# One turned context per batch for both layers, in two buffers of 128 rows, with the key and value biases added in ScalarE's copies

## The chip, the core and the metric

The kernel runs on one core of one Trainium2 chip. The metric is the device time of one execution in microseconds (us), the median of several runs. The engines are TensorE (PE; its weight loads are PEld), VectorE (DVE), ScalarE (ACT), GpSimd (POOL) and SyncE (SP), which issues nearly all transfers.

## What is computed

Two layers over 16 batches of 256 tokens with 128 channels. Each layer attends with 16 heads of 8 channels to the batch's context (1601 rows of 64 channels); layer 0 also attends causally to itself and has a ternary feed-forward, layer 1 has a mixture of eight experts. What the change touches, cut from the reference:

```python
# layer 0
q = _heads(x @ Wq + bq); k = _heads(x @ Wk + bk); v = _heads(x @ Wv + bv)
y = softmax(where(causal, q k^T * scale, -inf)) @ v
qc = _heads(x @ Wcq + bcq)
kc = _heads(cross_input @ Wck + bck)
vc = _heads(cross_input @ Wcv + bcv)
y = y + softmax(qc kc^T * scale) @ vc
return y.transpose(0, 2, 1, 3).reshape(...) @ Wp + bp
# layer 1
kh = heads(k @ Wk + bk); vh = heads(v @ Wv + bv)      # k = v = the same ctx_512
out = softmax(qh kh^T * scale) @ vh
```

Both layers read the same context `ctx_512` of the batch. Both need it turned, with the 64 channels on the partitions, to multiply it by the weights of keys and values.

## The kernel before

All arithmetic is 32-bit. A cross job is one quad of four heads over the 1601 keys, in 13 tiles of up to 128 keys; a self job has two tiles. Phase 0 of a turn of the big loop runs layer 0's jobs of batch t (four cross, four self: 60 slots), phase 1 runs layer 1's jobs of batch t-1 (four cross: 52 slots). One slot is one tile: TensorE makes its scores in two banks of PSUM (`ST`, a ring of three, line 1440), ScalarE takes the exponentials of each bank (`probs`, line 1007, called the pair below), and TensorE multiplies the previous slot's `probs` by the values (`PV`, line 1461). At the end of a job ScalarE copies `PV` to `yt` (line 996), and TensorE turns it for VectorE (`Y`).

Beside the scores of a slot other work is placed by tables written by hand. `BESIDE` lists names by phase and slot, `SEND_AT` SyncE's transfers, and `move` shifts them for the first and last batches, where two phases are merged. VectorE's row maxima (`MX`, a ring of two, TensorE line 1408, VectorE line 1152) for coming jobs are dealt out among the slots, up to two in one. Every engine runs its part of a slot in program order. Steps whose result ScalarE takes use the `ST` ring too (`for_act`), so such a step stands between the scores of two slots in that ring, and each fill waits until the bank three back is free.

The names that the change touches:

- `ctxT0.c`, `ctxT1.c` (c = 0, 1): the context of a batch, loaded as 12 tiles of 128 rows with two tiles side by side (128 columns), is turned by TensorE two tiles at a time (lines 1488 and 1490). ScalarE copies the upper and lower 64 rows apart, so that the tiles stand in order in `ctxT`, 65 rows by 1601 columns (lines 959 and 961); the 65th row holds ones. This is done once for layer 0 (phase 1, slots 0 and 3) and again for layer 1 (phase 0, slots 0 and 3), each time from a fresh load of the batch's context (`ctx0`, `ctx1`).
- `key0.c`, `key1.c` (c = 0 to 3): 512 columns of keys, the last 65. `wck` has 65 rows, the last of them the bias. TensorE makes the chunk in four column tiles of 32, ScalarE writes it twice to `kpart` (lines 967 and 968, the second rounded), GpSimd takes the difference (line 825). After chunk 3 SyncE sends the keys to `key_rows` in memory (`keys0`, `keys1`) and then quad by quad into `KX`, from which maxima and scores read.
- `val0.c`, `val1.c`: values, the same way with `wcv`, copied to `VX` (line 945).
- `yT0`, `yT1`: the attention's result, turned, copied to `yT` (line 945) for the projection.

Key chunks lie in phase 1 at slots 5, 8, 13 and 19 for layer 0 and in phase 0 at slots 15, 20, 22 and 24 for layer 1.

Of the kernel before, what the change touches and what calls it, by code (L numbers as in the profile page):

```python
# [11 lines left out]
ACT = mybir.ActivationFunctionType  # L12
# [13 lines left out]
TAIL = NK - FULL * P  # L26
HID = 512
# [18 lines left out]
CHUNKS = [(c * CHUNK, min(CHUNK, NK - c * CHUNK)) for c in range(4)]  # L46
MXW = [402, 402, 402, 402]
# [17 lines left out]
def plan():  # L65
# [60 lines left out]
def maximum_steps():  # L126
# [33 lines left out]
    0: ["keys0.3"], 7: ["ctx0", "x"], 11: ["q3"], 13: ["Q3"], 26: ["keys1"], 28: ["keys1.0"], 30: ["keys1.1"],  # L160
    44: ["keys1.2"], 59: ["keys1.3", "out"]}, {
    5: ["ctx1"], 9: ["q0"], 11: ["q1"], 15: ["q2"], 19: ["keys0"], 20: ["Q0"], 21: ["keys0.0"], 24: ["Q1"],
# [13 lines left out]
def moved_places():  # L176
# [4 lines left out]
    def move(turn, to, slots):  # L181
# [5 lines left out]
    move((0, 0), (0, 0), {"ctx0": 0, "x": 1})  # L187
    move((0, 1), (0, 0), {"ctxT0.0": 4, "ctxT0.1": 5, "ln0a": 5, "ln0b": 7, "ctx1": 8, "xT0": 9, "qc0": 10, "q0": 11, "k0": 12,
# [7 lines left out]
    move((16, 0), (15, 1), {**LAYER1, "ctxT1.0": 8, "ctxT1.1": 9, "key1.0": 11, "key1.1": 14, "key1.2": 17, "key1.3": 20,  # L196
# [15 lines left out]
FIRST_ORDER = {"ctxT0.0": 0, "ln0a": 1, "ctxT0.1": 2, "ln0b": 4, "key0.0": 6, "key0.1": 7, "key0.2": 8, "key0.3": 9, "xT0": 11, "qc0": 12,  # L212
# [7 lines left out]
             "ctx1", "sq", "ssq", "rms0", "rms1")  # L220
PRE0_NAMES = ("ln0a", "ln0b", "xT0", "qc0", "q0", "k0", "v0", "q1", "q2", "Q0", "Q1", "Q2", "xb0", "ctx0", "x")


class Turn:
# [13 lines left out]
    def runs(self, name, phase):  # L238
# [6 lines left out]
        if name in PRE0_NAMES:  # L245
            return self.next0
        if name == "keys0.3":
            return self.attention0
        for start in ("ctxT", "keys", "key", "val"):
            if name[0:len(start)] == start:  # L250
                return self.attention1 if name[len(start)] == "1" else self.next0
# [5 lines left out]
    def maxima(self, phase, slot):  # L257
        return [(job, n) for job, n in MAXIMUM_AT[phase][slot]
                if (self.attention1 if job.layer else self.next0 if phase == 1 else self.attention0)]

# [138 lines left out]
def flamingo_gated_blocks(nc, w, x_d, ctx_d, out_d):  # L399
# [6 lines left out]
    with ExitStack() as stack:  # L406
# [22 lines left out]
        wck = [sb(f"wck{i}", [CC + 1, C]) for i in range(2)]  # L429
        wcv = [sb(f"wcv{i}", [CC + 1, C]) for i in range(2)]  # L430
# [29 lines left out]
        ctxT = sb("ctxT", [CC + 1, NK])  # L460
# [127 lines left out]
        def mask_half(tile, parity, half):  # L588
# [4 lines left out]
            (wck[0][0:CC, :], w["L0_xattn_Wck"]), (wck[0][CC:CC + 1, :], w["L0_xattn_bck"].unsqueeze(0)),  # L593
            (wcv[0][0:CC, :], w["L0_xattn_Wcv"]), (wcv[0][CC:CC + 1, :], w["L0_xattn_bcv"].unsqueeze(0)),
# [13 lines left out]
            (wck[1][0:CC, :], w["L1_xattn_Wk"]), (wck[1][CC:CC + 1, :], w["L1_xattn_bk"].unsqueeze(0)),  # L608
            (wcv[1][0:CC, :], w["L1_xattn_Wv"]), (wcv[1][CC:CC + 1, :], w["L1_xattn_bv"].unsqueeze(0)),
# [22 lines left out]
        def _(sp):  # L632
# [11 lines left out]
            def load_context(t, layer):  # L644
# [3 lines left out]
                readers = (("ctxT0.1", 0), ("ctxT1.1", 0), ("ctxT0.1", 1))[1 - layer:]  # L648
                for name, back in readers:
                    if t.has(name, back):  # L650
                        hold(act_full, t.act(name, back))
                        break
                b = t.i + 1 - layer
# [85 lines left out]
            for n, s in enumerate(TIMETABLE):  # L739
# [29 lines left out]
        def _(pool):  # L769
# [6 lines left out]
            g.memset(ctxT[CC:CC + 1, :], 1.0).then_inc(pool_set, 1)  # L776
# [6 lines left out]
            def set_constants():  # L783
# [121 lines left out]
        def _(act):  # L905
# [40 lines left out]

            def context(t, what, layer, c):
# [4 lines left out]
                if what == "ctxT":  # L952

                    filled(t, name)
                    pairs_in = 4 if c == 0 else FULL // 2 - 4
                    first, n = 4 * 2 * P * c, pairs_in * P
                    dst = ctxT[0:CC, first:first + 2 * n].rearrange("c (k o p) -> c k o p", o=2, p=P)
# [4 lines left out]
                    last.then_inc(act_free, 1)  # L962
                elif what == "key":
# [3 lines left out]
                    a.copy(kpart[1][:, at:at + n], MS[:, 0:n])  # L967
                    a.copy(rounded(kpart[0][:, at:at + n]), MS[:, 0:n]).then_inc(act_free, 1)  # L968
# [41 lines left out]
            for n, s in enumerate(TIMETABLE):  # L1010
# [5 lines left out]
                for t, phase, name in s.names:  # L1016
# [11 lines left out]
                    elif name[0:4] == "ctxT":  # L1028
                        context(t, "ctxT", int(name[4]), int(name[6]))
# [326 lines left out]
        def _(pe):  # L1356
# [117 lines left out]

            def context(t, what, layer, c):
# [202 lines left out]
```

## Time and profile before

| | us |
|---|---|
| median of 3 runs (3388.26 to 3393.37) | 3392.53 |
| the profiled execution | 3394.06 |
| its span | 3392.3 |
| TensorE busy in it | 3147.3 |
| VectorE busy | 2746.9 |
| ScalarE busy | 2540.4 |
| GpSimd busy | 486.4 |

The mean granted clock is 0.982 of full speed. After the start the turns of the loop repeat each other closely, each some 203 us long. The rows below come from the turn that begins at 1618.73 us, where phase 0 begins; phase 1 begins at 1734.15 us.

### The profile page before, as it was taken

The numbers are of one execution on the slowest core, as the hardware profiler recorded it, in microseconds if no ns is written. First come the engines' busy times: TensorE is split into PE (matmuls) and PEld (weight loads), VectorE is DVE, ScalarE is ACT, GpSimd is POOL, SyncE is SP. The second block draws the span as 40 slices with busy tenths as digits, with TensorE's granted clock in tenths as the row PEclk, the third lists the DMA queues.
The fourth block names the chain that finished last, engine by engine and source line by source line (L and its number), as shares of the span: only waits on it lengthen the run. The fifth ranks groups of instructions, "written<-read, shape, count | busy, mean of one in ns | idle before, by whom it ended". The sixth has DMA issues, their size and how long they took to land.

```text
span 3392.3 us, 113608 instructions
## 1 busy us (share of the span) xinstructions
PE 3147.3 (93%) x46796; PEld 1725.6 (51%) x46796; DVE 2746.9 (81%) x4687; ACT 2540.4 (75%) x5344; POOL 486.4 (14%) x980
## 2 busy tenths in 40 slices
PE   5888999999999999999999999999999999999887
PEld 2444554555545455554555545555554555555444
DVE  5667888888888888888888888888888888888784
ACT  2767877778787787777777787787877777787765
POOL 2111111111011111111111011111111111111100
PEclk6989999999999999999999999999999999999999
DMA  5413424323243431424323243431424333342210
GB/s 148 138 54 84 116 82 123 90 84 82 83 121 90 114 91 50 114 81 124 90 88 77 83 122 90 114 91 51 119 75 124 90 92 74 86 117 84 83 28 6
DMA packets 126580, 309.55 MB, mean 91 GB/s; under 512 B 18116, under 2 KB 76152, under 8 KB 126072
## 3 DMA queue, kind: packets, MB, share of 16 engines
q1 hardware_dynamic: 124920, 301.96, 31.7%
q8 instruction: 379, 6.21, 0.8%
q14 instruction: 129, 1.06, 0.1%
q10 hardware_dynamic: 1152, 0.33, 0.0%
HBM read 160.08 MB, written 142.15 MB: 89 GB/s over the span
## 4 chain that ended last, share of the span: by engine, by line
PE 63%; ACT 14%; DMA 8%; DVE 7%; issue 6%; POOL 1%; SPq 1%; DVEq 0%; ACTq 0%; POOLq 0%
PE PV L1461 19%; PE ST L1440 15%; PE MX L1408 11%; ACT probs L1007 9%; PE ST L1389 7%; PE MX L1389 6%; DMA key_rows<-kpart 5%; DVE mx L1152 4%; DMA KX<-key_rows 3%; ACT wide_a L1063 1%; PE MX L1420 1%; PE MX L1414 1%; POOL probs L857 1%; ACT kpart L967 1%; DVE wide_b L1271 1%
## 5 line engine op out<-in xcount | busy, mean ns | idle before, releaser
L1007 ACT ACTIVATE probs<-ST 128x512 f32<-128x512 f32 (+2 forms) x3584 | 1916.8, 587 | 596.2 <-PE ST L1440 589.6
L1152 DVE TENSOR_REDUCE mx<-MX 128x2 f32<-128x804 f32 x2048 | 1957.9, 991 | 303.4 <-PE MX L1408 281.3
L1461 PE MATMUL PV<-probs,VX 128*9 128x256 f32 x13312 | 1040.5, 384 | 1.9 <-issue 0.8
L1440 PE MATMUL ST<-QX,KX 64*128 64x256 f32 (+1 forms) x6656 | 799.4, 314 | 111.0 <-ACT probs L1007 71.7
L1408 PE MATMUL MX<-KX,QX 62*128 62x402 f32 x4096 | 843.4, 400 | 57.9 <-DVE mx L1152 21.3
L1440 PEld LDWEIGHTS ST<-QX,KX 64*128 64x128 f32 (+1 forms) x6656 | 539.8, 182 | 527.6 <-ACT probs L1007 429.4
L1408 PEld LDWEIGHTS MX<-KX,QX 62*128 62x128 f32 x4096 | 405.8, 187 | 357.6 <-issue 148.2
L1461 PEld LDWEIGHTS PV<-probs,VX 128*9 128x9 f32 x13312 | 197.9, 88 | 314.0 <-issue 224.7
L844 POOL CAST npart<-nm 128x8 fp32r<-128x8 f32 x192 | 37.3, 194 | 1150.6 <-DVE nm L1167 900.3
L825 POOL TENSOR_TENSOR kpart<-kpart 128x512 f32<-128x512 f32 (+1 forms) x128 | 132.9, 1038 | 295.7 <-ACT kpart L968 295.6
L857 POOL TENSOR_SCALAR_AFFINE_SELECT probs<-probs 128x512 f32<-128x512 f32 x128 | 81.4, 636 | 649.6 <-ACT probs L1007 649.5
L1063 ACT ACTIVATE wide_a<-ST,bias_gu 128x256 f32<-128x256 f32 x248 | 104.0, 470 | 72.6 <-PE ST L1389 52.2
L1156 DVE TENSOR_REDUCE mx<-MX 128x4 f32<-128x512 f32 x128 | 88.3, 690 | 63.7 <-PE MX L1420 63.6
L1389 PE MATMUL MX<-xnT,up 128*32 128x256 f32 x2048 | 135.4, 382 | 2.0 <-DVE probs L1271 2.0
L1389 PE MATMUL MX<-down,wide_b 128*32 128x128 f32 x3968 | 135.0, 274 | 2.1 <-DVE wide_b L1271 0.2
L1389 PE MATMUL ST<-xnT,gate 128*32 128x256 f32 x2048 | 134.9, 381 | 0.0
L1286 DVE SCALAR_TENSOR_TENSOR acc<-MX,wts,acc 128x128 f32<-128x128 f32 x224 | 68.2, 346 | 75.4 <-PE MX L1389 75.4
L1389 PEld LDWEIGHTS MX<-down,wide_b 128*32 128x32 f32 x3968 | 110.3, 110 | 28.9 <-DVE wide_b L1271 9.5
L1271 DVE SCALAR_TENSOR_TENSOR wide_b<-MX,bias_gu,wide_a 128x256 f32<-128x256 f32 x248 | 108.6, 480 | 13.1 <-PE MX L1389 9.1
L1389 PE MATMUL ST<-ctxT,wck 65*32 65x512 f32 (+1 forms) x1024 | 115.1, 513 | 2.8 <-ACT bias_col L916 2.3
L1389 PE MATMUL ST<-wcv,ctxT 65*32 65x128 f32 (+1 forms) x3264 | 112.2, 273 | 0.4 <-issue 0.4
L1389 PEld LDWEIGHTS ST<-wcv,ctxT 65*32 65x32 f32 (+1 forms) x3264 | 92.1, 109 | 16.7 <-ACT kpart L968 2.7
(189 smaller groups left out, 2613.9 us busy)
## 6 DMA issues: line engine op xcount, KB each, us to landing
key_rows<-kpart SPq DMA_DIRECT2D x64, 1601.0 KB, 8.5
KX<-key_rows SPq DMA_DIRECT2D x256, 400.2 KB, 5.5
query_rows<-qpart SPq DMA_DIRECT2D x128, 256.0 KB, 2.4
QX<-query_rows SPq DMA_DIRECT2D x64, 256.0 KB, 4.4
ctx<-in_ctx SPq DMA_DIRECT2D x32, 384.0 KB
QS<-query_rows SPq DMA_DIRECT2D x32, 256.0 KB, 6.5
KS<-query_rows SPq DMA_DIRECT2D x32, 256.0 KB, 7.7
max_rows<-nT SPq DMA_DIRECT2D x384, 4.0 KB
```

The lines of the kernel that those rows point to most:

```text
L825: g.tensor_tensor(kpart[1][:, s], kpart[1][:, s], kpart[0][:, s], ALU.subtract).then_inc(kparts_ready, 1)
L857: g.affine_select(out=v, in_=v, pattern=[[0, HQ], [1, P]], compare_op=ALU.is_ge, fill=0.0, base=0, channel_multiplier=-1).then_inc(masked, 1)
L1007: a.activation(probs[0:rows, slot % P_RING, half * cols:(half + 1) * cols], act_bank(t, unit)[0:rows, 0:cols], ACT.Exp).then_inc(act_free, 1)
L1063: last = a.activation(gb[:, f, :], act_bank(t, name)[:, f * T:(f + 1) * T], ACT.Identity, bias=bias_gu[:, n:n + 1])
L1152: v.reduce_max(mx[:, k, first:first + QT * 4 + 1:QT * 4], banks[:, :, 0:MXW[n % 4]], AX_X).then_inc(dve_free, 1)
L1156: v.reduce_max(out, banks[:, :, 0:PARTS * P].rearrange("p b (r n) -> p b r n", r=PARTS), AX_X).then_inc(dve_free, 1)
L1271: s = v.scalar_tensor_tensor(out=hh[:, f, :], in0=dve_bank(t, name)[:, f * T:(f + 1) * T], scalar=bias_gu[:, n:n + 1], in1=tg[:, f, :], op ...
L1286: s = v.scalar_tensor_tensor(out=acc[:, q, :], in0=dve_bank(t, name)[:, q * C:(q + 1) * C], scalar=wts[:, q, e:e + 1], in1=src[:, q, :], o ...
L1389: last = t_.matmul(out[at:end, :], lhsT[:, at:end], rhs, start=start, stop=stop)
L1408: last = t_.matmul(banks[:, j * CHUNK:j * CHUNK + keys], max_operand(side, h, slice(q * P, (q + 1) * P)), max_operand(KX, h, slice(at, at ...
L1440: last = t_.matmul(banks[half][0:n, pair * (T - lo):(pair + 1) * (T - lo)], score_operand(keys, h, slice(tile * P, tile * P + n)), score_o ...
L1461: last = t_.matmul(PV[32 * j:32 * j + D + 1, lo:T], vals[0:n, tile, h, :], probs[0:n, k % P_RING, at * (T - lo):(at + 1) * (T - lo)], star ...
```

## The change

The context of a batch is turned once, in phase 1, for both layers. The turned tiles are no longer put in order. TensorE's result of two tiles (even tile in the upper 64 rows, odd tile in the lower) is copied whole to one of two buffers `ctxT[i]` of 128 rows by 833 columns; layer 1 uses the buffer one turn after layer 0. The order of the keys and values along the 1601 positions becomes all even tiles, then all odd tiles, then the last 65 rows. To pick one half of the rows, the weights are held twice in 128 rows, with zeros in the other 64. Key chunk 1 has columns of both halves and becomes two matmuls of 256 columns for each column tile. The bias row is gone: the key bias is added as a column by the two ScalarE writes to `kpart`, the value bias by the copy to `yT` (the weights of a row's softmax sum to one). The slots of all steps that stay are the same; `ctxT1.0`, `ctxT1.1` and the load `ctx1` go.

```diff
 BESIDE = [{
-    0: ["ctxT1.0", "ln2a", "Y1.3"], 1: ["ln2b"], 2: ["yT1"], 3: ["ctxT1.1"], 4: ["proj1"], 5: ["ln3a"], 6: ["xb1"],
+    0: ["ln2a", "Y1.3"], 1: ["ln2b"], 2: ["yT1"], 4: ["proj1"], 5: ["ln3a"], 6: ["xb1"],
...
-    5: ["ctx1"], 9: ["q0"], 11: ["q1"], 15: ["q2"], 19: ["keys0"], 20: ["Q0"], 21: ["keys0.0"], 24: ["Q1"],
+    9: ["q0"], 11: ["q1"], 15: ["q2"], 19: ["keys0"], 20: ["Q0"], 21: ["keys0.0"], 24: ["Q1"],
...
+KEY_PIECES = [[(0, 0, 0, 4 * P)], [(0, 4 * P, 0, 2 * P), (1, 0, 2 * P, 2 * P)], [(1, 2 * P, 0, 4 * P)], [(0, PAIRS * P, 0, TAIL)]]
...
-        wck = [sb(f"wck{i}", [CC + 1, C]) for i in range(2)]
-        wcv = [sb(f"wcv{i}", [CC + 1, C]) for i in range(2)]
+        wck = [[sb(f"wck{i}_{half}", [P, C]) for half in range(2)] for i in range(2)]
+        wcv = [[sb(f"wcv{i}_{half}", [P, C]) for half in range(2)] for i in range(2)]
+        bias_key = sb("bias_key", [P, 2])
+        bias_val = sb("bias_val", [P, 2])
...
-        ctxT = sb("ctxT", [CC + 1, NK])
+        ctxT = [sb(f"ctxT{i}", [P, PAIRS * P + TAIL]) for i in range(2)]
...
-            g.memset(ctxT[CC:CC + 1, :], 1.0).then_inc(pool_set, 1)
+            for even, odd in (wck[0], wcv[0]):
+                link(g.memset(even[CC:P, :], 0.0))
+                link(g.memset(odd[0:CC, :], 0.0))
+            link(g.memset(ctxT[1][CC:P, PAIRS * P:PAIRS * P + TAIL], 0.0))
+            g.memset(ctxT[0][CC:P, PAIRS * P:PAIRS * P + TAIL], 0.0).then_inc(pool_set, 1)
...
-                    if c:
-                        a.copy(ctxT[0:CC, FULL * P:NK], MS[0:CC, n:n + TAIL])
-                    for odd in range(2):
-                        last = a.copy(dst[:, :, odd, :], MS[odd * CC:(odd + 1) * CC, 0:n].rearrange("c (k p) -> c k p", p=P))
+                if c:
+                    a.copy(ctxT[to][0:CC, PAIRS * P:PAIRS * P + TAIL], MS[0:CC, n:n + TAIL])
+                a.copy(ctxT[to][:, first:first + n], MS[:, 0:n]).then_inc(act_free, 1)
...
-                    a.copy(kpart[1][:, at:at + n], MS[:, 0:n])
-                    a.copy(rounded(kpart[0][:, at:at + n]), MS[:, 0:n]).then_inc(act_free, 1)
+                    v = bias_key[:, layer:layer + 1]
+                    a.activation(kpart[1][:, at:at + n], MS[:, 0:n], ACT.Identity, bias=v)
+                    a.activation(rounded(kpart[0][:, at:at + n]), MS[:, 0:n], ACT.Identity, bias=v).then_inc(act_free, 1)
...
-                        turned(t, name, yT[:, :], lambda bank: bank[:, 0:T])
+                        filled(t, name)
+                        v = bias_val[:, int(name[2]):int(name[2]) + 1]
+                        a.activation(yT[:, :], act_bank(t, name)[:, 0:T], ACT.Identity, bias=v).then_inc(act_free, 1)
...
-                    by_columns(MS[:, 0:n], wck[layer][:, :], ctxT[:, at:at + n], start=True, stop=True).then_inc(act_full, 1)
-                    return
+                    for half, at, to, n in KEY_PIECES[c]:
+                        last = by_columns(MS[:, to:to + n], wck[layer][half][:, :], rows[:, at:at + n], start=True, stop=True)
...
+                    half, n = int(PAIRS <= k < FULL), P if k < FULL else TAIL
+                    at = (PAIRS if k == FULL else k % PAIRS) * P
+                    last = by_columns(MS[0:n, (k % 4) * C:(k % 4 + 1) * C], rows[:, at:at + n], wcv[layer][half][:, :],
+                                      start=True, stop=True)
```

On ScalarE, phase 0, slots 0 to 3, in a turn of the steady loop. L1007 is a pair of exponentials for each slot, L996 the copy to `yt`. Before:

```order
258 L996 COPY yt<-PV 128x256
259 L961 COPY ctxT<-ST 64x4x128 x2
260 L1007 ACTIVATE probs<-ST 128x512 x4
261 L945 COPY yT<-ST 128x256
262 L1007 ACTIVATE probs<-ST 128x512 x2
263 L959 COPY ctxT<-ST 64x65
264 L961 COPY ctxT<-ST 64x2x128 x2
265 L1007 ACTIVATE probs<-ST 128x512 x4
```

And in the changed kernel, whose line 1022 is the exponential:

```order
254 L1011 COPY yt<-PV 128x256
255 L1022 ACTIVATE probs<-ST 128x512 x4
256 L1050 ACTIVATE yT<-ST,bias_val 128x256
257 L1022 ACTIVATE probs<-ST 128x512 x6
258 L1005 COPY nT<-ST 40x128
```

The five copies between the pairs are gone; the one to `yT` stays in its place and reads the value bias.

On TensorE, phase 0, slots 3 to 5: scores (ST<-QX,KX), a maximum (MX<-KX,QX), values of the slot before (PV) and the steps beside them. Before:

```order
723 L1440 MATMUL ST<-QX,KX 128x256 x4
724 L1408 MATMUL MX<-KX,QX 128x402 x2
725 L1461 MATMUL PV<-probs,VX 9x256 x4
726 L1488 MATMUL ST<-ident,ctx 128x128 x2
727 L1490 MATMUL ST<-ident,ctx 64x65
728 L1440 MATMUL ST<-QX,KX 128x256 x4
729 L1408 MATMUL MX<-KX,QX 128x402 x2
730 L1461 MATMUL PV<-probs,VX 9x256 x4
731 L1389 MATMUL MX<-wo,yT 32x128 x8
732 L1440 MATMUL ST<-QX,KX 128x256 x4
```

In the changed kernel:

```order
730 L1457 MATMUL ST<-QX,KX 128x256 x4
731 L1425 MATMUL MX<-KX,QX 128x402 x2
732 L1478 MATMUL PV<-probs,VX 9x256 x4
733 L1457 MATMUL ST<-QX,KX 128x256 x4
734 L1425 MATMUL MX<-KX,QX 128x402 x2
735 L1478 MATMUL PV<-probs,VX 9x256 x4
736 L1406 MATMUL MX<-wo,yT 32x128 x8
737 L1457 MATMUL ST<-QX,KX 128x256 x4
```

The transposes of the context are gone, and the scores of slot 4 follow the values of slot 2 at once.

On ScalarE, phase 1, slots 3 to 8, with the context's last piece and the key chunks 0 and 1 of layer 0. Before:

```order
199 L945 COPY yT<-ST 128x256
200 L959 COPY ctxT<-ST 64x65
201 L961 COPY ctxT<-ST 64x2x128 x2
202 L1007 ACTIVATE probs<-ST 128x512 x4
203 L990 COPY nT<-ST 40x128
204 L967 COPY kpart<-ST 128x512
205 L968 CAST kpart<-ST 128x512
206 L1007 ACTIVATE probs<-ST 128x512 x6
207 L967 COPY kpart<-ST 128x512
208 L968 CAST kpart<-ST 128x512
```

In the changed kernel:

```order
195 L1050 ACTIVATE yT<-ST,bias_val 128x256
196 L969 COPY ctxT<-ST 64x65
197 L970 COPY ctxT<-ST 128x256
198 L1022 ACTIVATE probs<-ST 128x512 x4
199 L1005 COPY nT<-ST 40x128
200 L982 ACTIVATE kpart<-ST,bias_key 128x512
201 L983 ACTIVATE kpart<-ST,bias_key 128x512
202 L1022 ACTIVATE probs<-ST 128x512 x6
203 L982 ACTIVATE kpart<-ST,bias_key 128x512
204 L983 ACTIVATE kpart<-ST,bias_key 128x512
```

Nothing moves; two copies of 64 rows become one of 128, and the key writes read the bias column.

## Rows read from the trace of the kernel before

**Rows 1.** The page, part 1: busy us, share of the span, instructions.

```profile
PE 3147.3 (93%) x46796; PEld 1725.6 (51%) x46796; DVE 2746.9 (81%) x4687; ACT 2540.4 (75%) x5344; POOL 486.4 (14%) x980
```

**Rows 2.** The page, part 4: the chain that ended last, by engine.

```profile
PE 63%; ACT 14%; DMA 8%; DVE 7%; issue 6%; POOL 1%; SPq 1%; DVEq 0%; ACTq 0%; POOLq 0%
```

**Rows 3.** Groups by line and shape: count | busy us, mean ns | idle us before.

```profile
L1007 ACT ACTIVATE probs<-ST 128x512 f32<-128x512 f32 x3200 | 1737.8, 596 | 551.0 <-PE ST L1440 544.7
...
L961 ACT COPY ctxT<-ST 64x512 f32<-64x512 f32 x64 | 37.5, 586 | 7.0 <-PE ST L1488 6.6
...
L981 ACT ACTIVATE qpart<-ST,bias_col 128x256 f32<-128x256 f32 x64 | 30.7, 479 | 4.2 <-PE ST L1389 1.3
...
L961 ACT COPY ctxT<-ST 64x256 f32<-64x256 f32 x64 | 23.5, 367 | 0.4
...
L945 ACT COPY xnT<-ST 128x256 f32<-128x256 f32 x48 | 17.9, 374 | 5.4 <-PE ST L1564 5.4
```

**Rows 4.** Timeline, ScalarE, phase 0, slots 0 to 4: start us, length us, what.

```profile
1619.95 1.19 ACT L961 COPY ctxT<-ST 64x512 f32<-64x512 f32 x2
1621.16 1.09 ACT L1007 ACTIVATE probs<-ST 128x512 f32<-128x512 f32 x2
...
1624.28 1.09 ACT L1007 ACTIVATE probs<-ST 128x512 f32<-128x512 f32 x2 [0.36 <-PE ST L1440]
...
1626.29 1.08 ACT L1007 ACTIVATE probs<-ST 128x512 f32<-128x512 f32 x2
```

**Rows 5.** Timeline, TensorE, the same slots.

```profile
1620.49 0.50 PE L1440 MATMUL ST<-QX,KX 64*128 64x256 f32 x4
...
1624.87 0.44 PE L1488 MATMUL ST<-ident,ctx 128*128 128x128 f32 x2
...
1625.51 0.50 PE L1440 MATMUL ST<-QX,KX 64*128 64x256 f32 x4
...
1627.10 0.50 PE L1440 MATMUL ST<-QX,KX 64*128 64x256 f32 x4
```

**Rows 6.** Timeline, ScalarE and then TensorE, phase 1, slots 5 to 7.

```profile
1745.27 0.58 ACT L967 COPY kpart<-ST 128x512 f32<-128x512 f32 x1 [1.03 <-PE ST L1389]
1745.76 0.59 ACT L968 CAST kpart<-ST 128x512 fp32r<-128x512 f32 x1
1746.23 1.11 ACT L1007 ACTIVATE probs<-ST 128x512 f32<-128x512 f32 x2
1747.56 1.08 ACT L1007 ACTIVATE probs<-ST 128x512 f32<-128x512 f32 x2 [0.23 <-PE ST L1440]
...
1746.99 0.51 PE L1440 MATMUL ST<-QX,KX 64*128 64x256 f32 x4 [0.25 <-ACT probs L1007]
```

**Rows 7.** Timeline, VectorE, phase 1, slots 2 to 6.

```profile
1736.95 2.79 DVE L1152 TENSOR_REDUCE mx<-MX 128x2 f32<-128x804 f32 x3
...
1740.39 3.79 DVE L1152 TENSOR_REDUCE mx<-MX 128x2 f32<-128x804 f32 x4
```

**Rows 8.** Timeline, ScalarE: a pair of 256 columns without and with a bias column.

```profile
1642.89 0.66 ACT L1007 ACTIVATE probs<-ST 128x256 f32<-128x256 f32 x2
...
1669.38 0.84 ACT L1063 ACTIVATE wide_a<-ST,bias_gu 128x256 f32<-128x256 f32 x2 [0.23 <-PE ST L1389]
```

**Rows 9.** The chain that ended last in order of time, phase 1.

```profile
1771.51 11.36 DMA key_rows<-kpart
1783.23 5.58 DMA KX<-key_rows
```

**Rows 10.** Waits, whole span: us in total, times, longest.

```profile
PE MX L1408 <- DMA KX<-key_rows: 18.5, 15, 7.9
```

**Rows 11.** Timeline, TensorE: the gate projection and key chunk 1, each with what follows.

```profile
1507.90 1.04 PE L1389 MATMUL ST<-xnT,gate 128*32 128x256 f32 x16
1508.88 0.45 PE L1408 MATMUL MX<-KX,QX 62*128 62x402 f32 x2
...
1749.36 1.04 PE L1389 MATMUL ST<-ctxT,wck 65*32 65x512 f32 x8
1750.34 0.45 PE L1408 MATMUL MX<-KX,QX 62*128 62x402 f32 x2
```

More of the change, by code:

```diff
@@ L26 @@
 TAIL = NK - FULL * P
+PAIRS = FULL // 2
 HID = 512
@@ L246, in runs @@
             return self.next0
+        if name[0:4] == "ctxT":
+            return self.next0
         if name == "keys0.3":
             return self.attention0
-        for start in ("ctxT", "keys", "key", "val"):
+        for start in ("keys", "key", "val"):
             if name[0:len(start)] == start:
@@ L259, in maxima, with context_buffer @@
                 if (self.attention1 if job.layer else self.next0 if phase == 1 else self.attention0)]
+    def context_buffer(self, layer):
+        return (self.i + self.at(1 - layer, layer)) % 2
     def attends(self, phase):
@@ L642, in hold, with load_context @@
                 sp.wait_ge(sem_, value)
-            def load_context(t, layer):
+            def load_context(t):
                 if t.i == FIRST:
                     return
[L648 to L653, printed above, removed]
+                hold(act_full, t.act("ctxT.1", 1))
+                b = t.i + 1
                 sp.dma_start(ctx[:, 0:FULL * CC], ctx_main[b]).then_inc(ctx_in, 16)
@@ L795, in set_constants @@
                 link(g.memset(ones[:, :], 1.0))
+                for even, odd in (wck[1], wcv[1]):
+                    link(g.memset(even[CC:P, :], 0.0))
+                    link(g.memset(odd[0:CC, :], 0.0))
                 for e in range(NE):
@@ L951, in context @@
                 MS = act_bank(t, name)
[L952 to L957, printed above, removed]
-                    if c:
-                        a.copy(ctxT[0:CC, FULL * P:NK], MS[0:CC, n:n + TAIL])
-                    for odd in range(2):
-                        last = a.copy(dst[:, :, odd, :], MS[odd * CC:(odd + 1) * CC, 0:n].rearrange("c (k p) -> c k p", p=P))
-                    last.then_inc(act_free, 1)
-                elif what == "key":
+                if what == "key":
                     filled(t, name)
@@ L1028, in _ @@
                     elif name[0:4] == "ctxT":
-                        context(t, "ctxT", int(name[4]), int(name[6]))
+                        turn_context(t, int(name[5]))
                     elif name[0:3] in ("key", "val"):
@@ L1494, in context @@
                 for k in tiles:
-                    n = P if k < FULL else TAIL
-                    last = by_columns(MS[0:n, (k % 4) * C:(k % 4 + 1) * C], ctxT[:, k * P:k * P + n], wcv[layer][:, :],
-                                     start=True, stop=True)
+                    half, n = int(PAIRS <= k < FULL), P if k < FULL else TAIL
+                    at = (PAIRS if k == FULL else k % PAIRS) * P
+                    last = by_columns(MS[0:n, (k % 4) * C:(k % 4 + 1) * C], rows[:, at:at + n], wcv[layer][half][:, :],
+                                      start=True, stop=True)
                 last.then_inc(act_full, 1)
@@ L1537, in beside @@
                 if name[0:4] == "ctxT":
-                    context(t, "ctxT", int(name[4]), int(name[6]))
+                    turn_context(t, int(name[5]))
                     return
```

58 lines of the change are left out of this document (33 added, 25 removed), and 2 rows, old and new, of the table BESIDE.

## The prediction

> **What bounds the kernel now.** I read the busy shares first, then the chain that ended last, then single stretches of the timeline engine by engine. TensorE is busy 93% of the span and ScalarE 75% [rows 1], and the chain lies 63% on TensorE and 14% on ScalarE [rows 2]. So neither is full everywhere: the two run in a closed loop. A slot is one tile of one quad's scores: TensorE fills two ST banks (matmuls ST), ScalarE empties them with a pair of exponentials, and the ring has three banks. In an ordinary slot the next scores wait only until the first exponential of the pair has ended. A pair that starts at 1746.23 lets the next scores start at 1746.99, and the next pair starts 0.57 after those, at 1747.56: one slot is 1.33 us [rows 6]. A step beside it that takes an ST bank too (a context turn, a key chunk) lets the next scores wait for the second exponential as well, and its copy stands before the next pair on ScalarE. What counts is therefore not ScalarE's sum but whether, in the slot that an edit touches, the copy or TensorE ends last. The whole repeats with each of the 16 batches, so I work out one turn of the loop, phase 0 and phase 1 apart, and multiply.
>
> **The ScalarE sum misleads.** Before, each context is turned twice. The two halves of each piece are copied apart: 64 copies of 64x512 at 586 ns and 64 of 64x256 at 367 ns [rows 3]. After, 16 of 128x512 and 16 of 128x256 remain. A whole 128x512 evaluation takes 596 ns [rows 3], so the partitions cost nothing, and some 45 us of ScalarE work go. Against it stand 256 key copies that read a bias column. That sum would say faster; the places say otherwise.
>
> **Removed in phase 0: the two turns for layer 1.** Slot 0: scores of slot 1 start at 1620.49 [rows 5], so their exponentials could start 0.57 later, at 1621.06, but the two copies from 1619.95 hold ScalarE until 1621.16 [rows 4]. Taken away, the slot is 0.10 shorter; the wait for the previous job's values then ends last. Slot 3: the pair starts at 1624.28 and the copies push the next one to 1626.29, 2.01 us [rows 4]. Without them ScalarE alone would give 0.70. But TensorE is next: without the transposes of 1624.87 the next scores start 0.76 after the pair, at 1625.04 instead of 1625.51 [rows 5], and from there to the following scores (1627.10) TensorE has 1.59 us of its own in a row, the projection among it [rows 5]. So 0.47 comes through. Gain of phase 0: 0.57 us a turn.
>
> **Halved in phase 1: the turn for layer 0.** Its copies shrink from two to one for each piece, on ScalarE about 0.6 in slot 0 and 0.4 in slot 3. In slot 0 the same 0.10 could come through, in slot 3 no more. But VectorE is the late one there. It runs three maxima from 1736.95 and four from 1740.39 without a stop [rows 7], and TensorE's next maximum waits for its bank. I take nothing; 0.2 a turn, 2.8 us in all, is the other end.
>
> **Added: the key biases.** Each key chunk is written twice by ScalarE; both become activations with a bias column. No row shows that at 512 columns. At 256, a pair of exponentials without such a column takes 0.66 and a pair with one takes 0.84 [rows 8], so 0.18 for a chunk. The means of a plain 256-column copy and a biased one, 374 and 479 ns [rows 3], give 0.21, the upper end; the lower is zero, if other work covers it. Is it covered? Key chunk 0 of layer 0 (slot 5): the copies start at 1745.27 and 1745.76, and the next pair starts at 1746.23 with no idle time before it; the scores after that pair (1746.99) then wait for ScalarE [rows 6]. Nothing hides it. The same picture stands at the chunks of slots 8 and 13. In slot 19 the 65-column chunk is not followed by a pair at once, but it is the last part of the keys: from it hang GpSimd's split, then the transfer to key_rows (from 1771.51, 11.36 us) and the one to KX (5.58 us) [rows 9]. TensorE waits for these each turn: 15 waits, 18.5 us in total, 7.9 of it at the start [rows 10]. So phase 1 loses 4 x 0.18 = 0.72 a turn. In phase 0 the layer 1 chunks of slots 15, 20 and 22 lie the same way, 3 x 0.18 = 0.54; the small one in slot 24 is followed by a ScalarE pause and costs nothing. The delay does not die out before the keys' transfer: each slot after these is of the loop kind in which the scores wait for ScalarE or TensorE runs in a row.
>
> **Chunk 1 in two pieces.** It becomes eight matmuls of 256 columns in place of four of 512. The gate projection has that very shape (16 records of 256 columns): from 1507.90 to the next matmul at 1508.88 is 0.98 us. Key chunk 1 goes from 1749.36 to 1750.34, 0.98 as well [rows 11]. So I charge nothing.
> The Trainium skill ("TensorE: Matmul & The Clock Gate", section on LDWEIGHTS) speaks against the split: a load of the stationary operand costs its columns over 1.2 GHz, 27 ns for 32 columns. Eight more records would be an estimated 0.21 us a chunk, some 6 us in all if nothing overlaps; by the two equal stretches above the trace does not agree. A sum by that rule would be 3408.
>
> **The value biases.** They go into the turned y, one copy a turn and layer, 0.09 more each. In phase 0 ScalarE waits for TensorE behind it, in phase 1 the shorter context copies follow it and give it back: nothing. The value copies and matmuls keep their shapes; 128 rows instead of 65 change no duration, as the copies show.
>
> **The rest.** The second context load of a batch goes; no wait on it is in the chain. At the start one 64x512 and one 64x256 copy, 0.95 us [rows 3], go ahead of the key chunks, unless the weight loads (now with more columns of 4 bytes a row) land later; I take half. The merged phases of the first and last batch have four turns' copies fewer and eight biased chunks more; they about cancel (from -1.5 to +1.5). Six clearing writes on GpSimd replace one of similar length.
>
> **The sum.** Phase 1 runs 14 times in steady form: 14 x 0.72 = +10.1. Phase 0 runs 15 times: 15 x (0.54 - 0.57) = -0.5. Ends: -0.5. Together +9.1 us. The profiled execution took 3394.06 (span 3392.3); it would take 3403.2. The median of the runs is 3392.53, so I forecast **3401.6**, 0.27% slower. A change under 0.2% (6.8 us) can't be told from none here.
>
> **Rivals.** (a) The biases are covered and the removed turns count: the price of 0.18 falls away because a bias read overlaps the operation before it at 512 columns. Then 15 x 0.57 + 0.5 + the 2.8 of phase 1 come off: about 3381 to 3383, faster. For it: some 20 us less ScalarE work on balance. Against: [rows 8] shows the price in back-to-back pairs. It decides from a bias price under 0.03 us. (b) Half absorbed: VectorE's runs of maxima, or the slot behind a key chunk, take up a third to a half of the key delays: +1 to +6, 3393 to 3399, no change. For it: slot 21 has some TensorE work of its own behind the key chunk. Against: the ordinary slot has no slack. (c) The split chunk costs loads: 31 chunks by 0.1 to 0.2 us add 3 to 6 us: 3405 to 3408. Against: [rows 11]. (d) The change does not shorten the chain at all, since what goes in slot 3 is lost to the steps behind it: +7, so 3409.
>
> **Chances.** Forecast (3397 to 3406) 0.60; (a) 0.11; (b) 0.17; (c) and (d) together 0.12. The prices' own bounds (0.21 for 0.18: +2; phase 1 gains: -3; ends: 2 either way) fill the forecast's width. Its low edge is still within 0.2%, 0.14 of its 0.60. Slower: 0.46 + 0.12 = 0.58. Within 0.2%: 0.17 + 0.14 = 0.31. Faster: 0.11. The range reaches over (b) and (c): 3390 to 3409, and leaves out (a) and a little above.
>
> **What would show it.** Right: the chunk's two writes to kpart follow each other by 0.57 instead of 0.48 us; slot 3 of phase 0 takes 1.31 and the one behind it 1.6; slots 5, 8 and 13 of phase 1 are longer by 0.18; slots 0 and 3 of phase 1 as before; ScalarE's busy time falls by some 20 us while the span grows. Wrong: key writes of unchanged spacing, or a key delay that is gone some slots later, or two 256-column pieces that take over 1.05 us.

## The result and the profile after

| | before | after |
|---|---|---|
| median of 20 runs each | 3394.4 us (3388.26 to 3400.56) | 3405.98 us (3397.66 to 3410.46) |
| profiled execution | 3394.06 | 3407.06 |
| its span | 3392.3 | 3405.3 |

The ratio is 1.0030, 95% interval 1.0023 to 1.0037: 10.2 us slower, between 7.8 and 12.6. The forecast was 9.1 us. The mean granted clock is the same, 0.980 against 0.982.

The page of the changed kernel, part 1 and the chain's shares by engine, against [rows 1, 2]:

```profile
PE 3138.8 (92%) x46940; PEld 1722.4 (51%) x46940; DVE 2751.8 (81%) x4687; ACT 2520.6 (74%) x5232; POOL 487.3 (14%) x989
...
PE 62%; ACT 14%; DMA 8%; DVE 7%; issue 6%; POOL 1%; SPq 1%; DVEq 0%; ACTq 0%; POOLq 0%
```

ScalarE is 19.8 us less busy and TensorE 8.5 us less, and yet the span is 13 us longer. The groups by line and shape of the changed kernel, against [rows 3] (count | busy us, mean ns):

```profile
L982 ACT ACTIVATE kpart<-ST,bias_key 128x512 f32<-128x512 f32 x96 | 66.0, 688 | 47.6 <-PE ST L1406 45.3 <-issue 2.3
L983 ACT ACTIVATE kpart<-ST,bias_key 128x512 fp32r<-128x512 f32 x96 | 65.2, 680 | 0.0
...
L970 ACT COPY ctxT<-ST 128x512 f32<-128x512 f32 x16 | 9.8, 615 | 5.9 <-PE ST L1497 5.9
...
L970 ACT COPY ctxT<-ST 128x256 f32<-128x256 f32 x16 | 5.9, 367 | 0.0
```

Of the 61.0 us of wide context copies, 15.7 are left. The key writes take 688 and 680 ns; plain ones stand under the first experiment, 586 and 593.

The timeline of ScalarE around slot 5 of phase 1, and the next scores on TensorE, against [rows 6]:

```profile
1753.65 0.69 ACT L982 ACTIVATE kpart<-ST,bias_key 128x512 f32<-128x512 f32 x1 [1.03 <-PE ST L1406]
1754.23 0.68 ACT L983 ACTIVATE kpart<-ST,bias_key 128x512 fp32r<-128x512 f32 x1
1754.80 1.08 ACT L1022 ACTIVATE probs<-ST 128x512 f32<-128x512 f32 x2
1756.11 1.08 ACT L1022 ACTIVATE probs<-ST 128x512 f32<-128x512 f32 x2 [0.22 <-PE ST L1457]
...
1755.54 0.50 PE L1457 MATMUL ST<-QX,KX 64*128 64x256 f32 x4 [0.44 <-ACT probs L1022]
```

The two writes follow each other by 0.58 us, before by 0.49. From the first write to the pair it is 1.15 us, before 0.96. The scores behind the pair now wait 0.44 for ScalarE, not 0.25: the 0.19 lands on TensorE in full.

Slots 1 to 4 of phase 0 of an ordinary turn (the one before that of [rows 4, 5]), ScalarE and then TensorE:

```profile
1426.58 1.08 ACT L1022 ACTIVATE probs<-ST 128x512 f32<-128x512 f32 x2 [0.23 <-PE ST L1457]
1427.66 0.47 ACT L1050 ACTIVATE yT<-ST,bias_val 128x256 f32<-128x256 f32 x1
1428.39 1.08 ACT L1022 ACTIVATE probs<-ST 128x512 f32<-128x512 f32 x2 [0.26 <-PE ST L1457]
1429.70 1.09 ACT L1022 ACTIVATE probs<-ST 128x512 f32<-128x512 f32 x2 [0.23 <-PE ST L1457]
1431.33 1.08 ACT L1022 ACTIVATE probs<-ST 128x512 f32<-128x512 f32 x2 [0.54 <-PE ST L1457]
...
1430.18 0.62 PE L1406 MATMUL MX<-wo,yT 128*32 128x128 f32 x16
1430.73 0.50 PE L1457 MATMUL ST<-QX,KX 64*128 64x256 f32 x4
```

Slot 3 takes 1.31 us (1428.39 to 1429.70) in place of 2.01. The next takes 1.63 in place of 1.41, since TensorE makes the projection first and ScalarE idles 0.54. The biased `yT` copy is followed by a wait of 0.26 for TensorE: it costs nothing here.

A slot runs from the start of its first exponential to that of the next slot's; the table has means over turns 2 to 14 of the two profiled executions. The slots not named differ by less than 0.08.

| slot | before | after | forecast | measured |
|---|---|---|---|---|
| phase 0, slot 0 | 2.43 | 2.37 | -0.10 | -0.06 |
| phase 0, slots 3 and 4 | 3.43 | 2.94 | -0.47 | -0.49 |
| phase 0, slots 15, 20, 22 | 8.01 | 8.60 | +0.54 | +0.59 |
| phase 1, slots 5, 8, 13 | 8.03 | 8.62 | +0.54 | +0.59 |
| phase 1, slot 25 | 3.07 | 3.21 | 0 | +0.14 |
| phase 1, slot 30 (wait for KX) | 2.66 | 2.64 | +0.18 | -0.02 |
| phase 1, slots 0 and 3 | 4.64 | 4.59 | 0 | -0.04 |
| whole turn | | | +0.69 | +0.73 |

So the loss and the gain lie where the forecast put them, but for one row: the small chunk's 0.18 was put at KX, in slot 30, and what can be seen of it stands in slot 25. Slot 30 by itself says little, since its length scatters by 0.6 us from turn to turn. TensorE's waits over the whole span, first before and then after, against [rows 10] (us in total, times, longest):

```profile
PE ST L1440 <- DMA QX<-max_rows: 1.9, 7, 0.4
...
PE MX L1389 <- ACT yt L996: 12.3, 29, 0.6
```

```profile
PE MX L1425 <- DMA KX<-key_rows: 17.7, 15, 6.5
...
PE ST L1457 <- DMA QX<-max_rows: 5.9, 12, 2.0
...
PE MX L1406 <- ACT yt L1011: 20.2, 29, 1.0
```

The wait for the queries' maxima (`QX<-max_rows`) grew from 1.9 to 5.9 us. Of the latter 2.0 are one wait in the first phase; in slot 25 of the steady turns it grew from 1.5 to 3.9, that is 0.17 a turn. SyncE's queue in the changed kernel shows why:

```profile
1779.85 1.46 SPq L684 DMA_DIRECT2D key_rows<-kpart  x2
1781.36 2.42 SPq L746 DMA_DIRECT2D QX<-max_rows  x2
1783.88 2.46 SPq L727 DMA_DIRECT2D QX<-query_rows  x2
```

The keys' transfer waits for the last chunk, and the maxima of the next queries stand behind it in the queue; TensorE needs these first, in slot 25. What it has lost there it need not wait again for KX in slot 30; this last step is argued and not shown, as slot 30 scatters too much. Of the wait for `yt`, which grew from 12.3 to 20.2 us, slot 0 of phase 0 had 6.3 before and has 14.5 now: with the turn gone, TensorE arrives at the turned results before ScalarE's copy of them. That is why slot 0 gained 0.06 and not more.

### The profile page after: what moved, and what is told of

It reads as the page before. It is cut to its first block, busy times and chain, and to the rows that moved or that the text cites. A ratio compares the mean times of both kernels' runs of the same rounds, so it can differ in the third digit from the quotient of the medians.

```text
span 3405.3 us, 113749 instructions
## 1 busy us (share of the span) xinstructions
PE 3138.8 (92%) x46940; PEld 1722.4 (51%) x46940; DVE 2751.8 (81%) x4687; ACT 2520.6 (74%) x5232; POOL 487.3 (14%) x989
## 3 DMA queue, kind: packets, MB, share of 16 engines
q14 instruction: 128, 1.04, 0.1%
## 4 chain that ended last, share of the span: by engine, by line
PE 62%; ACT 14%; DMA 8%; DVE 7%; issue 6%; POOL 1%; SPq 1%; DVEq 0%; ACTq 0%; POOLq 0%
PE PV L1478 19%; PE ST L1457 15%; PE MX L1425 11%; ACT probs L1022 9%; PE ST L1406 7%; PE MX L1406 6%; DMA key_rows<-kpart 5%; DVE mx L1169 4%; DMA KX<-key_rows 3%; ACT kpart L983 2%; ACT wide_a L1080 1%; ACT kpart L982 1%; POOL probs L873 1%; PE MX L1437 1%; DVE wide_b L1288 1%
## 5 line engine op out<-in xcount | busy, mean ns | idle before, releaser
L1406 PE MATMUL ST<-ctxT,wck 128*32 128x256 f32 (+2 forms) x1280 | 114.9, 444 | 1.5 <-ACT bias_col L932 1.3
L1406 PE MATMUL ST<-wcv,ctxT 128*32 128x128 f32 (+1 forms) x3264 | 112.8, 274 | 0.4 <-issue 0.4
L982 ACT ACTIVATE kpart<-ST,bias_key 128x512 f32<-128x512 f32 (+1 forms) x128 | 76.3, 596 | 47.6 <-PE ST L1406 45.3
```

The source lines that it names most:

```text
L982: a.activation(kpart[1][:, at:at + n], MS[:, 0:n], ACT.Identity, bias=v)
L1406: last = t_.matmul(out[at:end, :], lhsT[:, at:end], rhs, start=start, stop=stop)
```

## The experiments

All ratios are to runs of the kernel before on the same chip.

### The key bias taken out

```diff
-v = bias_key[:, layer:layer + 1]
-a.activation(kpart[1][:, at:at + n], MS[:, 0:n], ACT.Identity, bias=v)
-a.activation(rounded(kpart[0][:, at:at + n]), MS[:, 0:n], ACT.Identity, bias=v).then_inc(act_free, 1)
+a.copy(kpart[1][:, at:at + n], MS[:, 0:n])
+a.copy(rounded(kpart[0][:, at:at + n]), MS[:, 0:n]).then_inc(act_free, 1)
```

> The changed kernel without the key bias: the two writes to kpart are plain copies again. It is left out for good reason: a key bias adds the same amount to all scores of a query, which a softmax takes back, so the result stays the same. Theory (the biased writes lengthen the chain by 0.2 us for each of seven chunks a turn, measured after the change): 14 x 0.8 + 15 x 0.6 = 20 us less than the changed kernel, 3385 us, 0.25 to 0.3% under the kernel before. Rival (something else of the change costs the time, the waits on the context, the zero halves, the split chunk): at most some us less than the changed kernel, still slower than before.

Measured: 3385.7 us, 0.9977 (0.9969 to 0.9986): faster than either kernel, and the 3385 of the theory. The groups of its key writes:

```profile
L981 ACT COPY kpart<-ST 128x512 f32<-128x512 f32 x96 | 56.3, 586 | 47.3 <-PE ST L1405 45.0 <-issue 2.3
...
L982 ACT CAST kpart<-ST 128x512 fp32r<-128x512 f32 x96 | 56.9, 593 | 0.0
```

The six full chunks' slots fall by 0.196 to 0.198 each and slot 25 by 0.20. The bias costs 0.53% (1.0030 - 0.9977), 18 us; the sum had 18.2. The rest of the change is worth 0.23%, 7.8 us of gain (the sum: 8.5 in the turns and 0.5 at the ends). A key bias adds the same number to every score of a query (the product of the query and the bias), and the softmax takes that out, so this version computes the same function.

### The bias alone, in the kernel before

```diff
-(wck[0][CC:CC + 1, :], w["L0_xattn_bck"].unsqueeze(0)),
+(bias_key[:, 0:1], w["L0_xattn_bck"].unsqueeze(1)),
```

and, not shown here, the same for layer 1, the weights' 65th row cleared, and the two `kpart` writes biased as in the changed kernel.

> The kernel before with only the key bias moved into the two writes to kpart (the bias row of the key weights is zero; everything else, both turns of the context too, as before). Theory: 20 to 22 us slower than before (1.006), since no chunk's two writes are covered but the last one's in phase 0. Rival (the price is paid only together with the shorter context work): under 10 us.

Measured: 1.0046 (1.0033 to 1.0059), 15.6 us. The full chunks cost the same here, 0.194 to 0.201 each, 1.19 a turn. But slot 25 grew by 0.05 alone, and slot 30, whose length scatters by 0.6 us between turns, fell by 0.21. So the size is below my 20 to 22, which had the small chunk in it, and agrees with the full chunks alone (1.19 x 14.5 turns = 17). It is far from the rival's under 10 us.

### The two halves of a turned piece copied apart

```diff
-a.copy(ctxT[to][:, first:first + n], MS[:, 0:n]).then_inc(act_free, 1)
+for odd in range(2):
+    rows = slice(odd * CC, (odd + 1) * CC)
+    last = a.copy(ctxT[to][rows, first:first + n], MS[rows, 0:n])
+last.then_inc(act_free, 1)
```

> The changed kernel with each context piece copied in two halves of 64 rows again, to the same places. Theory (VectorE is the late one in the first slots of phase 1, so the halving brought only some 0.08 us in slot 0, and about 1 us at the start of the program): 2 us slower than the changed kernel, 1.0036 of before; slot 3 of phase 1 unchanged. Rival (ScalarE is the late one there): 0.2 us or more in each of 14 turns and 1 at the start, 4 us or more.

Measured: 3403.99 us, 1.0032 (1.0020 to 1.0045). Slots 0 and 3 of phase 1 grew by 0.07 and 0.05 against the changed kernel, 0.12 a turn, 1.7 us, which the ratio can't show. Slot 0 is as expected (0.08); slot 3 was expected unchanged. The halved copies alone bring next to nothing, though ScalarE's busy time has them. VectorE's maxima of the changed kernel in these slots run on, the small steps between them included, without a stop, as in [rows 7]:

```profile
1745.29 2.79 DVE L1169 TENSOR_REDUCE mx<-MX 128x2 f32<-128x804 f32 x3
...
1748.72 3.83 DVE L1169 TENSOR_REDUCE mx<-MX 128x2 f32<-128x804 f32 x4
```

### The bias for layer 0 only, and without the last chunk

```diff
+if layer:
+    a.copy(kpart[1][:, at:at + n], MS[:, 0:n])
+    a.copy(rounded(kpart[0][:, at:at + n]), MS[:, 0:n]).then_inc(act_free, 1)
+    return
```

> The changed kernel with the bias left out for layer 1's key chunks alone (slots 15, 20, 22 and 24 of phase 0 write plain copies), so that only phase 1 pays it. My theory: the three full chunks of phase 0 give 3 x 0.20 us back in each of some 15 turns, 9 us less than the changed kernel, about 3397 us, 1.0005 of the kernel before. Rival (what layer 1's writes lose is slack that the transfers behind them set, so layer 0's chunks, whose transfer TensorE waits for in slot 30 of phase 1, carry the whole loss): as the changed kernel, 1.003.

Measured: 3393.79 us, 1.0006 (0.9997 to 1.0015), 0.01% from the theory. Phase 0's chunks carry 0.24% (1.0030 - 1.0006), 8.1 us, and phase 1's 0.29% (1.0006 - 0.9977), 9.8. The rival, that phase 0 has slack, falls.

```diff
+if layer == 0 and c == 3:
+    a.copy(kpart[1][:, at:at + n], MS[:, 0:n])
+    a.copy(rounded(kpart[0][:, at:at + n]), MS[:, 0:n]).then_inc(act_free, 1)
+    return
```

This version leaves the bias out of 65 of layer 0's 1601 keys and keeps it in the others, so it does not compute the same function; it serves for its time alone.

> The changed kernel with the bias left out for layer 0's last chunk alone (65 columns, slot 19 of phase 1), after which the transfer of the keys to HBM is issued. Theory: that chunk's pair is 0.2 us later with the bias, and with it the transfers of keys and of the new queries' maxima that stand behind it in SyncE's queue; slot 25 of phase 1 goes back from 3.21 to 3.07 us, and the time falls by 0.14 x 14 = 2 us, to 1.0025. Rival (slot 25's loss follows from TensorE and ScalarE standing later in it, by the full chunks): slot 25 stays at 3.21 us and the time at 1.003.

Measured: 3398.49 us, 1.0017 (1.0008 to 1.0026). Slot 25 went to 3.03, below the 3.07 of before, while the full chunks' slots stayed. TensorE's wait there:

```profile
PE ST L1461 <- DMA QX<-max_rows: 3.8, 8, 2.3
```

It was 5.9 us in 12 times. Of the 3.8, 2.3 are one wait in the first phase, so that slot 25 has 1.5 left, as the kernel before. All kernels of this document agree: slot 25 takes 3.12 to 3.21 us in the nine that bias layer 0's last chunk and 3.01 to 3.07 in the five that don't, 0.12 on average. So slot 25's loss is the small chunk's, through the queue. The fall of 0.13% is 4.4 us where 2 were expected; 0.18 x 14 gives 2.5, and the intervals of the two ratios overlap.

### Without the bias of the new k rows as well

```diff
+if which == 2:
+    a.copy(qpart[:, 2, 1, :], MS[:, 0:T])
+    a.copy(rounded(qpart[:, 2, 0, :]), MS[:, 0:T]).then_inc(act_free, 1)
+    return
```

on top of the kernel without the key bias.

> The changed kernel with its key writes as plain copies (as in the kernel without the key bias) and with the bias of layer 0's new k rows (k0, slot 14 of phase 1) left out as well; both only add the same number to all scores of a query. My theory: each of the two writes of k0 loses 0.09 us, so slot 14 of phase 1 loses 0.18 us in 16 turns: 3 us less than the kernel without the key bias, 3382 to 3383 us, 0.997 of the kernel before. Rival (slot 14 of phase 1 is one in which the next scores wait for something else): no difference from the kernel without the key bias, 3385 to 3386 us, 0.998.

Measured: 3383.88 us, 0.9976 (0.9965 to 0.9986), the rival's value. The two writes became shorter (groups of ScalarE, with a bias and without):

```profile
L999 ACT ACTIVATE qpart<-ST,bias_col 128x256 f32<-128x256 f32 x48 | 22.8, 474 | 3.5 <-PE ST L1409 0.8
...
L996 ACT COPY qpart<-ST 128x256 f32<-128x256 f32 x16 | 6.4, 401 | 0.0
```

The first row is a mean over all biased writes; those of slot 14 itself took 0.50 us each and take 0.40 and 0.43 plain, 0.17 us for the two. But slot 14 did not become shorter: it differs by less than 0.01. Nearly the same price counts in full in the slots of the key chunks and is worth nothing here.

### Chunks in two pieces, and in four

```diff
-KEY_PIECES = [[(0, 0, 0, 4 * P)], ...
+KEY_PIECES = [[(0, 0, 0, 2 * P), (0, 2 * P, 2 * P, 2 * P)], ...
```

> The changed kernel with the other full key chunks made in two pieces of 256 columns too (64 more split chunks). Theory (two pieces of 256 columns take as long as one of 512): no change against the changed kernel. Rival (each more weight load of 32 columns is paid, by the Trainium skill's 27 ns and eight records a chunk): 0.2 us a chunk, 13 us slower than the changed kernel, 1.007 of before.

Measured: 3414.88 us, 1.0063 (1.0050 to 1.0075). That is the rival's value, 1.007, within the interval. Yet the key chunks' slots are as in the changed kernel to 0.01 us; slot 35 of phase 0 is 0.47 longer and slot 30 of phase 1 0.34.

> The changed kernel with every full key chunk written in four pieces of 128 columns, 16 matmuls for 4. The kernel with two pieces in every chunk was 9 us over the changed one, while its slots with key chunks were as long as before, and the excess lay in slot 35 of phase 0 (+0.47 us) and slot 30 of phase 1 (+0.34 us), where TensorE waits for nothing that the profile shows (issue) or for KX behind a stretch in which the DMA engines are full. Theory (TensorE's own instructions arrive late there, and more of them make it worse): the key chunks' slots grow by less than 0.05 us each, TensorE's waits for issue grow, and the excess over the changed kernel is 15 to 30 us, 1.008 to 1.012. Rival (a piece costs TensorE its own time where it stands): slots 5, 8, 13 of phase 1 and 15, 20, 22 of phase 0 grow by 0.1 us or more each, with slots 30 and 35 as in the changed kernel.

Measured: 3403.19 us, 1.0029 (1.0018 to 1.0041), no excess, and the key chunks' slots are longer by 0.02 us at the most. So the theory and the rival both fall: neither a piece nor a larger number of instructions costs time by itself. TensorE's timeline, a full chunk in one piece (the changed kernel) and in four, each with what follows:

```profile
1767.59 1.04 PE L1406 MATMUL ST<-ctxT,wck 128*32 128x512 f32 x8
1768.63 0.50 PE L1457 MATMUL ST<-QX,KX 64*128 64x256 f32 x4
```

```profile
1758.63 1.06 PE L1407 MATMUL ST<-ctxT,wck 128*32 128x128 f32 x32
1759.67 0.50 PE L1458 MATMUL ST<-QX,KX 64*128 64x256 f32 x4
```

1.04 us to the next matmul in both. By the load price of the Trainium skill that I weighed ("TensorE: Matmul & The Clock Gate", section "LDWEIGHTS (loading the stationary operand)") 24 more records would be an estimated 0.65 us, if nothing overlapped. The trace shows none of it, and the same page (section "Architectural detail: the array is 16× 32×32, not 1× 128×128") says that TensorE can pull a load ahead of running matmuls.

What then was the excess? The kernel with two pieces, one late turn: TensorE in slot 35 of phase 0, and the DMA share in the stretch before that slot and in it (the windows view ends each line with the granted clock, the DMA share and GB/s):

```profile
671.75 0.30 PE L1407 MATMUL MX<-pick_y,yt 128*32 128x36 f32 x9
673.53 0.26 PE L1407 MATMUL MX<-pick_y,yt 128*32 128x36 f32 x3 [1.48 <-issue]
```

```profile
664.40:670.70 6.30, 5.96 (x114) 3.67 (x106) 5.14 (x9) 4.03 (x10) 0.40 (x2) 1.00 0.99 221
670.70:673.70 3.00, 1.52 (x39) 1.01 (x32) 0.69 (x1) 1.33 (x3) 0.00 (x0) 1.00 0.05 11
```

In the middle of 16 equal matmuls TensorE stands still for 1.48 us and waits for nothing that the profile shows. I then counted its records (matmuls, weight loads and those of its sequencer, which runs the program of the engine) up to the start of slot 35, modulo 256. In ten kernels the slot was late (over 1.9 us) in 44 of the 50 turns whose count lay between 128 and 196, and in none of the other 100. The band was drawn on these same turns, and six of the ten kernels have the same counts to within a few, so that this is a description and not yet a test. A turn of the changed kernel has 6085 such records, 197 modulo 256, so that the count walks through all values. With two pieces it has 6149, 5 modulo 256, and stays between 128 and 196 for most of the kernel.

### The same instructions, moved

```diff
 pe.wait_ge(pool_set, 1)
+for _ in range(56):
+    t_.matmul(ST[0][:, 0:NE], ident[:, :], ident[:, 0:NE], start=True, stop=True)
```

at TensorE's start; 8 in place of 56 in the second, 24 in the others. The first two are the kernel with two pieces.

> The kernel with every key chunk in two pieces, with 56 tiny matmuls of the identity put at TensorE's very start, where it waits for the context (10.8 us): 112 more instructions with their weight loads, into a bank that is overwritten. Theory: slot 35 of phase 0 is late (over 1.9 us) only in turns in which TensorE's instruction count at its start, taken modulo 256, lies between 128 and 196, in ten kernels so far; with two pieces everywhere a turn has 6149 instructions, 24 x 256 + 5, so that 13 of 15 turns lie there. Moved by 112, none does: slot 35 falls from 2.55 to about 1.9 us, the time by 6 to 10 us, from 1.006 to about 1.004. Rival (the two pieces in every chunk cost what they cost, wherever the instructions lie): slot 35 stays, 1.006.

> The same with 8 tiny matmuls (16 instructions) at the start. Theory: 11 of 15 turns still lie between 128 and 196, so slot 35 stays at about 2.4 to 2.5 us and the time within 3 us of the kernel that is not moved, 1.005 to 1.006. Rival (extra matmuls at the start help by themselves, by warming the clock or otherwise): as much gain as with 56.

> The changed kernel with 24 tiny matmuls (48 instructions) at TensorE's start. Its turns have 6085 instructions, 23 x 256 + 197, so that the position walks through all values whatever the start: slot 35 of phase 0 is late in 3 turns in place of 4. By the means of the other slots at each position over ten kernels the sum would fall by up to 9 us; most of that is a fit to few turns, so I expect 0 to 6 us less than the changed kernel, 1.001 to 1.003. Rival (position matters only in slot 35): within 1 us of the changed kernel, 1.003.

> The changed kernel without the key bias and without k0's bias, with 24 tiny matmuls at TensorE's start. Expected the same step as for the changed kernel against its own: 0 to 6 us below 3384 us, 0.996 to 0.9975. Rival (no effect of the position beyond slot 35): 0.9975.

Measured: 56 matmuls 1.0123 (1.0104 to 1.0142); 8 matmuls 1.0056 (1.0039 to 1.0072); the changed kernel with 24 1.0055 (1.0043 to 1.0067); the one without the biases of keys and k0 with 24 1.0009 (1.0001 to 1.0018). The second lies where I expected it, the other three missed, for two reasons. TensorE's first rows, with 56, are these: its matmuls, and its sequencer's updates of semaphores (the durations in ns, then the first and the last start in us):

```profile
10.61 24.03 PE L1382 MATMUL ST<-ident 128*128 128x8 f32 x112 [10.61 <-issue]
...
L1379 PEldq EVENT_SEMAPHORE  x62: 51/51/51, 1.2 to 10.5; - x62
```

The first reason: the matmuls are not hidden. TensorE is not waiting for the context before 10.6 us, as I had taken it. The kernel's own program begins there with `for s in counted: pe.sem_inc(s, BASE)`, 62 updates of semaphores, one every 0.15 us, the last at 10.5 us. The added matmuls stand behind these in program order, though GpSimd had made their operand, the identity, by 1.5 us. And each of them is two matmul records of 0.21 us. The first exponential is 22.6 us later with 56, 3.0 with 8, 10.2 and 11.1 with 24. With that taken off (each by the profiled execution), the ratios are 1.0056, 1.0047, 1.0025 and 0.9976: the last two are where their kernels without the extra matmuls stood, within the intervals. The second of the four owes 3.0 us of its 1.0056 to the late start, so its agreement is in part luck. Of the last two, 1.0025 lies within its theory's range and as near to its rival, and 0.9976 is the rival's value: no effect of the position on the whole time is shown by them.

The second reason: each matmul is also two weight loads, so that the shift was twice the intended, 224 and not 112 (32 and not 16, 96 and not 48). With 224, slot 35 starts at a count between 128 and 196 in 8 turns; the trace shows 8 late ones, and 6 more stalls in slot 36, 11.9 us above the usual length in the two slots together, where the unmoved kernel has 8.9, the one with 8 matmuls 8.1, the changed kernel 4.5 and the one with four pieces 1.0.

The band held in the four new kernels: late in 24 of 26 turns within 128 to 196, in none of 34 outside. In two of the 24, and in one of the ten kernels' 44, the count is 193 because TensorE had already stopped there when the slot began; by the turns around it it would have been 209 to 215, outside. So the upper edge is not sharp. But the same program, shifted, stalls in other turns of slot 35, those that the count names: the position decides which turns stall there. No shift that I tried took the excess of the two-piece kernel away. 4.4 us of it stand in slots 35 and 36 of the profiled executions (8.9 - 4.5); the whole is 9 us by the medians and 11 by the ratios. The rest stood in slot 30, which waits for KX, and is not settled: slot 30 takes 2.98 us there and between 2.13 and 2.69 in the other thirteen kernels, 2.26 in the same program with 8 matmuls more.

## Why the prediction was right, and where it was not

The direction and the main mechanism were right, and the forecast of 9.1 us lies within the measured 7.8 to 12.6. That the whole turn came out at 0.73 for 0.69 is in part luck: the full chunks cost 0.10 more than forecast, the small one 0.06 less, slots 0 and 3 of phase 1 gave back 0.04 that I had put at nothing. Point by point:

- **ScalarE's sum misleads**: shown. ScalarE's busy time fell by 19.8 us while the kernel became slower.
- **Price of a biased chunk**, 0.18: mis-sized by a tenth; six kinds of slot show 0.19 to 0.20. It came from a pair of 256 columns [rows 8]; the upper end of 0.21 was no better.
- **Nothing hides it in the six full chunks**: shown by the layer 0 version and the one without key biases, 18 us with the small chunk's part in it.
- **"TensorE waits for these each turn", the small chunk at KX**: this step failed. The delay reaches TensorE five slots earlier, by the maxima's transfer queued behind the keys'. I had read who waits for the transfer, but not what stands behind it in SyncE's queue. The size there is 0.12 on average over all kernels, 0.05 to 0.20 between single pairs of them, for 0.18. Whether some of it also stands in slot 30 is open, as that slot scatters too much: 2.60 on average with this bias and 2.51 without.
- **Slot 3 of phase 0, 0.47, TensorE next**: 0.49 with the slot behind it. **Slot 0**: 0.06 for 0.10, since `yt` became the late one.
- **Slots 0 and 3 of phase 1 bring nothing**: nearly so, 0.04 to 0.12 a turn, within the 0.2 that I kept as the other end.
- **The split of chunk 1 costs nothing**: right in its place, 1.04 us for 8 or 32 records. The value bias costs nothing that a slot shows, as said.
- **Ends, -0.5**: missed. The first exponential came 1.6 us sooner, but from there to the end of the first phase 1.8 us were lost, and 1.8 more in phase 0 of the next turn. In the profiled pair the ends sum to +2 to +3 us. Why these phases lost time stays open.

Rival (a), biases covered, is what the kernel without them would be (3385.7), a little above its 3381 to 3383. Rival (b), half absorbed, falls with the slots of the table, which carry the full price, and with the layer 0 version. Rival (c) had a price that no slot shows, 0.02 us at the most with four pieces; rival (d) falls with 0.9977.

## What to carry to other kernels

Price an edit at the slots where it lands: some 0.1 us for a biased write was worth 18 us in the key chunks and nothing at the new k rows, and 45 us of saved copies, with the rest of the change, were worth 8. Before a bias is moved, ask whether it is needed: one that adds the same number to all scores of a softmax can go. Of an operation that releases a transfer, follow also what is queued behind that transfer. And where an engine seems idle at a kernel's start, look at what its sequencer does.

## What the runs showed of the hardware

- A bias column costs ScalarE 0.08 to 0.10 us an operation at 512 columns as at 65: 688 against 586 ns and 680 against 593, 322 against 225 and, for the rounded write, 329 against 249. The Trainium skill ("ScalarE: Activation LUTs", section "What ACT_TABLE_LOAD costs") has about 93 ns for such an operand; the trace agrees. Rows of the 65-column write, after and in the version without key biases:

```profile
L982 ACT ACTIVATE kpart<-ST,bias_key 128x65 f32<-128x65 f32 x32 | 10.3, 322 | 0.0
...
L981 ACT COPY kpart<-ST 128x65 f32<-128x65 f32 x32 | 7.2, 225 | 0.0
```

- TensorE's instructions themselves come by a DMA queue. The pages of the changed kernel, of two pieces and of four have these rows (packets, MB, share of the DMA engines' time):

```profile
q8 instruction: 380, 6.23, 0.8%
...
q8 instruction: 384, 6.29, 0.8%
...
q8 instruction: 396, 6.49, 0.8%
```

  The changed kernel's records of TensorE are 2 x 46940 and 3577 of the sequencer, 97457: 256 a packet. The other two have 98481 and 101553 records: 1024 more are 4 packets more, and 4096 more are 16. Which turns stall in slot 35 behind the stretch of DMA share 0.99 goes by the count modulo 256: 68 of the 76 turns within the band are late, and none of the 134 outside it. That the full DMA engines hold such a packet back is the natural reading, but no run took that traffic away.
- In these two slots alone, two programs with the same work in each slot so differ by some 0.1% (4.4 us here), with the number of TensorE's instructions in a turn. That is about as wide as the interval of the result above. These slots do not bear on that result: their excess is 4.6 us in the kernel before and 4.5 in the changed one. In the whole time the effect is not separated from other scatter: the four-piece kernel has 3.5 us less in these slots than the changed kernel, and its ratio is the same within the interval.
- A semaphore update takes TensorE's sequencer 0.15 us when many stand in a row: the 62 at the kernel's start last from 1.2 to 10.5 us, and no matmul runs before they are done. So small extra matmuls behind them aren't free: 24 of them cost 10 us.
